# Earlier transposes of recurrent rows in a gating stage, and unread products on TensorE ahead of the expert tiles

**Profile.** How to read it: one execution, slowest core, us unless ns; L and a number is a source line. 1 busy time by engine, 2 the same in 40 slices (tenths; PEclk the granted TensorE clock), 3 DMA queues, 4 the chain that set the end, 5 groups by cost and what they waited for, 6 DMA issues and landing times. The chain is left out here.

```text
span 2213.5 us, 41489 instructions
## 1 busy us (share of the span) xinstructions
PE 1819.8 (82%) x15824; PEld 1296.9 (59%) x15824; DVE 1530.4 (69%) x3314; ACT 1007.2 (46%) x1964; POOL 770.3 (35%) x491
## 2 busy tenths in 40 slices
PE   2577887778888689974599799999999559999997
PEld 1345556456656568863377487777878434454543
DVE  3678878877876444556411599999998458888863
ACT  1565766766766344421111344444444224544442
POOL 0554754844844200033300466666565100000000
PEclk9868778787577799975555899999999769999999
DMA  2110110110111070000111000000000000000000
GB/s 74 46 46 6 42 47 6 42 46 4 44 55 31 6 199 1 1 1 15 38 40 37 15 7 5 7 6 7 7 4 2 6 10 5 15 10 10 11 5 10
DMA packets 91849, 53.49 MB, mean 24 GB/s; under 512 B 19941, under 2 KB 87045, under 8 KB 91655
## 3 DMA queue, kind: packets, MB, share of 16 engines
q1 hardware_dynamic: 89608, 46.65, 7.7%
q0 software_dynamic: 2048, 4.20, 0.7%
HBM read 25.21 MB, written 25.62 MB: 23 GB/s over the span
## 5 line engine op out<-in xcount | busy, mean ns | idle before, releaser
L2508 ACT ACTIVATE arena<-upper_banks 128x512 f32<-128x512 f32 x128 | 75.9, 593 | 162.3 <-PE upper_banks L2468 160.7
L3019 ACT ACTIVATE arena<-lower_banks,moe_b 128x512 f32<-128x512 f32 x128 | 87.9, 687 | 135.5 <-PE lower_banks L3009 125.9
L465 ACT ACTIVATE arena<-upper_banks 128x512 f32<-128x512 f32 x192 | 107.4, 593 | 78.9 <-PE upper_banks L436 48.4
L578 POOL TENSOR_TENSOR score_mha<-score_mha,row_max_mha 128x1024 f32<-128x1024 f32 x64 | 121.5, 1903 | 51.7 <-DVE row_max_mha L516 51.7
L436 PE MATMUL upper_banks<-ident,score_mha 128*128 128x128 f32 x512 | 108.5, 360 | 27.9 <-ACT score_mha L562 14.0
L2424 POOL TENSOR_TENSOR arena<-arena,fw_g 128x1024 f32<-128x1024 f32 x32 | 103.6, 3236 | 70.4 <-DVE arena L2411 70.4
L3035 PE MATMUL upper_banks<-arena,moe_w 128*128 128x512 f32 x256 | 124.5, 595 | 0.0
L3009 PE MATMUL lower_banks<-c_xT,moe_w 128*128 128x512 f32 x256 | 123.1, 598 | 0.0
L2438 POOL TENSOR_TENSOR arena<-arena 128x1024 f32<-128x1024 f32 x32 | 103.4, 3231 | 51.0 <-DVE arena L2433 51.0
L3028 DVE TENSOR_TENSOR arena<-arena,lower_banks 128x512 f32<-128x512 f32 x128 | 86.7, 683 | 49.5 <-ACT arena L3019 47.8
L436 PEld LDWEIGHTS upper_banks<-ident,score_mha 128*128 128x128 f32 x512 | 78.0, 183 | 66.3 <-issue 33.8
(11 more groups left out here) (488 smaller groups left out, 5158.3 us busy)
## 6 DMA issues: line engine op xcount, KB each, us to landing
routed_rows<-zero_row SPq DMA_DIRECT2D x9, 2048.0 KB, 9.5
ctx_cur<-in_ctx_dram SPq DMA_DIRECT2D x16, 256.0 KB, 2.9
arena<-routed_rows SPq DMA_DIRECT2D x39, 64.0 KB, 1.8
expert_rows<-arena SPq DMA_DIRECT2D x39, 64.0 KB, 1.5
moe_w<-in_L_ffn_W_dram SPq DMA_DIRECT2D x2, 1024.0 KB
out_dram<-arena SPq DMA_DIRECT2D x8, 256.0 KB, 2.3
arena<-in_mask_Bx1x1xS_ff_dram SPq DMA_DIRECT2D x16, 64.0 KB, 2.7
arena<-in_L_ffn_W_dram SPq DMA_DIRECT2D x8, 128.0 KB
```

Source lines behind the costliest of these rows:

```text
L465: nc.scalar.activation(PT[:, 4 * half:4 * half + 4, :], pair[2][:, 512 * half:512 * half + 512].rearrange("k (p q) -> k p q", p=4), ACT.Copy)\
L578: nc.gpsimd.tensor_tensor(sc, sc, bcast(row_max[stream][:, u % ring[stream], :], 2, SEQ), ALU.subtract)\
L3019: nc.scalar.activation(plan.hid[:, e % plan.ring, c, :], bank(i % 2), ACT.Relu, bias=w["moe1_b1"][:, e, c:c + 1])\
```

**Starting point.**

| what | value |
|---|---|
| time, median of 3 runs | 2221.81 us (2220.94 to 2221.94) |
| profiled execution | 2215.1 us, span 2213.5 us |
| mean granted TensorE clock | 0.841 |
| PE (TensorE products) busy | 1819.8 us, 82% of the span |
| PEld (weight loads, overlapping) busy | 1296.9 us, 59% |
| DVE (VectorE) busy | 1530.4 us, 69% |
| ACT (ScalarE) busy | 1007.2 us, 46% |
| POOL (GpSimd) busy | 770.3 us, 35% |

**Computes.**

```python
x = hidden_states.reshape(-1, c)                  # 4096 tokens x 128, normalised
x_red = x @ w_red
wg_n = wg / jnp.maximum(jnp.linalg.norm(wg, axis=1, keepdims=True), 0.0001)
gates = jax.nn.softmax(x_red @ wg_n.T, axis=1)    # eight experts
scores = jnp.max(gates, axis=1)
idx = jnp.argmax(gates, axis=1)
h = jnp.einsum('nc,ech->neh', x, W1) + b1[None]   # 128 -> 256
h = jax.nn.gelu(jnp.take_along_axis(h, idx[:, None, None], axis=1)[:, 0, :], approximate=False)
o = jnp.einsum('nh,ehc->nec', h, W2) + b2[None]   # 256 -> 128
o = jnp.take_along_axis(o, idx[:, None, None], axis=1)[:, 0, :] * scores[:, None]
```

**Modification.** On TensorE, the transposes of group g + 1's recurrent rows are issued after the transposes of group g's units and before group g's logit products; they came after these products before. GpSimd's copies that lay out the recurrent rows run one group further ahead, so that they are there. After the wait for the tile weights and ahead of the first expert tile, TensorE makes thirty products in bf16, each of 96 rows, 128 columns of weights (an identity) and 512 moving columns of a constant, into a PSUM bank that nothing reads before it is overwritten.

```diff
+        def unread_products(pe, count):
+            for _ in range(count):
+                nc.tensor.matmul(bank(7)[:, :], w["ident_bf16"][0:PART_ROWS, :],
+                                 w["sel"][:, 0:E // 2, :].rearrange("r e q -> r (e q)"), start=True, stop=True)
+
...
             @block.tensor
             def _(pe):
+                hidden_turn_tensor(pe, 0)
                 for g in range(GROUPS + 1):
-                    hidden_turn_tensor(pe, g)
                     places_tensor(pe, g - 1)
                     unit_turn_tensor(pe, g)
+                    hidden_turn_tensor(pe, g + 1)
                     logits_tensor(pe, g)
                 pe.wait_ge(S["tile_weights"], 1)
+                unread_products(pe, 30)
                 at = {}
                 for j in range(-1, EXPERT_TILES + 2):
                     tile_turn_tensor(pe, j + 1)
...
             @block.gpsimd
             def _(pool):
                 pool.wait_ge(S["ones_set"], 1)
-                for g in range(-1, GROUPS + 1):
-                    hidden_gpsimd(pool, g + 1)
+                for g in range(-2, GROUPS + 1):
+                    hidden_gpsimd(pool, g + 2)
                     scatter_gpsimd(pool, g - 1)
```

**Predicted.** The prediction took the expert tiles to be bound by TensorE at a granted clock of 0.50 and the gating by one chain over four engines. It summed 2221.8 - 11 - 47 + 5 = 2169 us, range 2150 to 2213 us.

**Outcome.** Change in run time: -3.5%.

| | before | after |
|---|---|---|
| time, median | 2221.38 us (2218.57 to 2221.94, 4 runs) | 2145.03 us (2133.51 to 2148.83, 4 runs) |
| ratio | | 0.965, 95% interval 0.9612 to 0.9688 |
| profiled execution, span | 2213.5 us | 2147.2 us |
| mean granted clock | 0.841 | 0.859 |

A forecast was written before the change was run, and what follows sets the result against it.

The forecast's parts named there:

- A tile at the high clock takes about 2.1 us.: Expert tiles: 2.1 us a tile at 2.4 GHz in place of 3.3 us, 47 us less over 39 tiles.
- The earlier transposes save about half of VectorE's wait of 3.22 us.: Gating: the move saves 1.6 us for each of seven groups, 11 us, as the logit products are pushed back.
- The products cost 5 us of delay.: Ahead of the first tile: thirty products take 11 to 18 us, about 6.5 us are free, so 5 us of delay.
- The gating's scatters might hold it.: Gating, in the slower end of 2228 us: GpSimd's scatters leave a gain of only 6 us; chance of slower 0.06.
- the clock never rises in the expert tiles by themselves: Expert tiles before the change: the granted clock stays at 0.50 though TensorE is busy for 10.00 of 10 us.

**Why the prediction was right in its mechanism and too small in its size.**

The main cause of the measured outcome is TensorE's clock in the 39 expert tiles. They are the second part of the phase, behind the gating, which routes the tokens in 8 groups. In the compared executions the tiles ran at a granted clock of 0.50 (1.2 GHz) before and at 1.00 (2.4 GHz) after, because thirty products that nobody reads raised the clock while TensorE waited for the first rows; the tiles took 134.5 us before and 73.3 us after, 61.2 of the 76.4 us. The rest is a gating that is 18.8 us shorter, less 2.8 us by which the products hold up the first tile.

The forecast was 2169 us, from 2221.8 - 11 (gating) - 47 (tiles) + 5 (products), with a range from 2150 to 2213 us; 2145 us lies 5 us below that range. Its mechanisms held, and all three terms were sized too cautiously. Of the 24 us of the miss 14 come from the tiles, 8 from the gating and 2 from the products:

- *A tile at the high clock takes about 2.1 us.* Too long: this is the step that failed first of all. The step was that copies and weight loads would not halve. But at 2.4 GHz TensorE was still the bound (busy 71.79 of 73.27 us), and a tile took 1.82 us in place of 3.36: close to the half, 1.68 us, and the half had been named as the floor. The weight loads did not quite halve (the load for a tile's turn went from 230 to 143 ns at the median), but they overlap the products, and VectorE's 0.7 us of copies per tile fits in behind them. 61 us in place of 47.
- *The earlier transposes save about half of VectorE's wait of 3.22 us.* They saved most of it: 18.8 us in place of 11. The forecast took off a part because the logit products would be pushed back. They were not: they began 0.05 us behind ScalarE's copy of the units, before and after. The transposes fit in beside that copy, for which TensorE had waited idle. The idle time of VectorE ahead of the addition fell from 25.7 to 4.7 us over the 8 groups, 21.0 us; its busy time in the gating rose by 2.2 us, and the difference is the 18.8 us that the gating got shorter.
- *The products cost 5 us of delay.* They cost 2.8 us: 9.33 us of products beside 6.6 us of wait that was there anyway. The forecast knew the price of one such product only as a record with its drain, 378 to 608 ns; back to back they started 0.43 us apart at the low clock and about 0.22 us apart at the high one.
- *The gating's scatters might hold it.* GpSimd did not set the pace: its busy time is the same (37.3 and 37.6 us) in a gating of 74.6 and of 55.9 us.

With all three terms as measured, the sum is 2221.8 - 18.8 - 61.2 + 2.8 = 2144.6 us. That it meets the 2145.0 us so closely is partly luck, since the start of the gating alone varied by 11 us between profiles. Each part was also run alone: with the earlier transposes only, the kernel took 2196.8 us and the tiles stayed at 0.50; with the products only, 2160.0 us and 1.00.

Two rivals for the products fell. If they helped by letting the loads run ahead, a plain wait would do as well: with TensorE held, in place of the products, until the seventh tile's rows had landed, the tiles took 133.6 us at 0.50. This is one execution, and the kernel before often stays at 0.50 too; it shows that early rows leave the pace as it was, and not how often the clock rises behind such a wait. If what counted were how the stage begins, products in its middle would do nothing: with the products put ahead of the turn of tile 21, the tiles ran at 0.50 before them and at 1.00 behind them, 112.8 us in all, in one execution.

One sentence of the prediction was wrong outright: that the clock never rises in the expert tiles by themselves. It doesn't in the profile that the prediction was read from. But of 35 executions of the unchanged kernel in this study 14 took 2154.6 to 2166.9 us and 21 took 2213.2 to 2226.3 us, and a profile of one of the 14 shows the clock rising about 5 us behind the first turn and the tiles taking 75.4 us. So for those executions the products bring nothing: with the products alone the kernel took 0.9993 (0.9948 to 1.0039) of two of them. What the products do is to make sure of a clock that the kernel before got only sometimes: all 8 timed executions with the products ahead of the tiles took 2133.5 to 2164.8 us. Against the middle of the 14, 2159.7 us, the change gains 14.7 us. The stages would give 18.1 us (18.8 of gating and 2.1 of tiles, less the 2.8 of delay); the 3.4 us between the two are less than the 11 us by which the start of the gating alone varied.

Which property of the products raises the clock (their type, their width, that they run back to back), and how few of them would do, no run tests. What decides between the two outcomes of the unchanged kernel stays open as well. TensorE's work at the start of the tiles is the same to a few hundredths of a microsecond. Timeline of TensorE's products, first from the profile with the tiles at 0.50 and then from the one in which the clock rose:

```profile
1090.10 0.45 PE L2104 MATMUL lower_banks<-ident,arena 128*128 128x128 f32 x1 [10.34 <-DMA arena<-routed_rows]
...
1092.11 1.22 PE L2123 MATMUL lower_banks<-moe_w,arena 128*128 x2 [0.46 <-DVE arena L2112]
...
1095.61 1.22 PE L2123 MATMUL lower_banks<-moe_w,arena 128*128 x2 [0.58 <-DVE arena L2112]
```

```profile
1087.96 0.45 PE L2104 MATMUL lower_banks<-ident,arena 128*128 128x128 f32 x1 [10.32 <-DMA arena<-routed_rows]
...
1090.00 1.22 PE L2123 MATMUL lower_banks<-moe_w,arena 128*128 x2 [0.47 <-DVE arena L2112]
...
1093.50 0.69 PE L2123 MATMUL lower_banks<-moe_w,arena 128*128 x2 [0.58 <-DVE arena L2112]
```

The third tile's first products start 5.51 and 5.54 us behind the first turn; the pair takes 1.22 us in the one and 0.69 us in the other. The Trainium skill, "TensorE: Matmul & The Clock Gate", section "What's actually happening", says that the clock is low by default, is released by a watch on TensorE's activity, and that this watch runs free of the kernel, so that the moment of release varies. The two profiles fit that as far as the same work had another outcome. That the clock then stayed low through 134 us of busy tiles goes beyond a moment that varies, and there the measurement stands. That the place in the watch decides is not shown; no run here moves it.

**What to carry to other kernels.**

Read the granted clock of each stretch before judging what a busy TensorE is worth: here 10 us busy of 10 meant half the pace for 39 tiles. Where TensorE waits anyway ahead of a long stretch that keeps a high clock, put dense unread products into that wait, and time the kernel often enough to see whether it sometimes got that clock without them: here 14 of 35 executions did. In a chain over several engines, work that the next group needs belongs where its engine waits for another; here four transposes fitted in beside ScalarE's copy, and saved 18.8 us without delaying the products behind them.

**What had not been expected of the hardware.**

The same tiles kept either clock: 0.50 for 134.5 us with TensorE busy for 132.5 of them, 1.00 for 73.3 us with 71.8 busy. Full busy time in the records is therefore no sign that the clock will rise.

In the denser gating a tiny cast of VectorE took up to 1.48 us, in three of eight groups; before it took 0.17 us, and 0.25 at most. It ends together with a copy of GpSimd that started within it; timeline of the kernel after:

```profile
1041.74 1.47 DVE L2014 CAST slot<-arena 128x4 int32<-128x4 f32 x1
1042.12 1.05 POOL L1870 COPY arena<-seq_x 128x512 f32<-128x512 f32 x1
```

The cast ends at 1043.21 us and the copy at 1043.17 us. The Trainium skill, "SBUF — State Buffer", section "Terms", says that VectorE and GpSimd share a pair of ports under an exclusive lock and that the loser is blocked whole. This pair of rows fits it, though the cast's record begins ahead of the copy's; no run here separates the two. The long instruction is not new, only another one than before: in the kernel before, a comparison of 128x32 elements (L1960) met GpSimd's copy in five groups and took 0.72 to 0.97 us there, and it takes 0.19 us everywhere in the kernel after. What the meetings cost on balance is part of the 2.2 us by which VectorE's busy time in the gating grew.
